# A four-layer graph network in one launch: attribute products cut in pieces, setup loads reordered, one layer's gathers changed from 5 to 4 or 5 a batch

## The edit

- The 101 attribute products are cut into pieces of 20, 24, 30 and 27: the first two in the setup, the third where all were, the last behind layer 1's linear product. The attributes are loaded in two parts, the first 44 stacks early; the 18 loads of weights are issued by ScalarE and not by SyncE.
- VectorE's setup is reordered, and `onehot8` is laid out with the tiles innermost, so that it is written contiguously and read with a stride.
- Layer 1's first one-hots are made in layer 0's `collect`, while TensorE transposes.
- In layer 2 batches fetch 4 or 5 tiles in turn by DMA, before 5 each. So 9 tiles of lookups a batch are stored in layer 0, not 8, and layer 2 loads them in parts of 5 and 3 or 4. Layer 2's first loads are issued earlier.

```diff
+PIECES = [(0, 20), (20, 44), (44, 74), (74, STACKS)]
+PIECE_BANK = [4, 4, 5, 4]
-BY_DMA = {0: (4, 4), 2: (5, 5), 3: (6, 6)}
+BY_DMA = {0: (4, 4), 2: (4, 5), 3: (6, 6)}
-HALF = 4
+HALF = 5
-        onehot8 = sb("onehot8", [P, TILES, W], bf16)
+        onehot8 = sb("onehot8", [P, W, TILES], bf16)
...
@@ SyncE
-            w = [(l0_w[:], a["L0_gnn_weight"].partition_broadcast(P)),
...
-                sp.dma_start(dst, src).then_inc(loaded["weights"], 16)
+            early = PIECES[1][1]
+            sp.dma_start(attr[:, 0:early, :], a["attr_stacks"][:, 0:early, :]).then_inc(loaded["attr0"], 16)
...
             def load_half(b, q, h):
-                lo, hi = ((0, HALF), (HALF, KEPT))[h]
-                sp.dma_start(lookup[:, q, :, lo * P:hi * P], kept(b, lo, hi)).then_inc(half_loaded[h][q], 16)
+                n = PICKS[2][q]
+                lo, hi = ((0, HALF), (HALF, n))[h]
+                sp.dma_start(lookup[:, q, :, lo * P:hi * P], kept(b, KEPT - n + lo, KEPT - n + hi)).then_inc(half_loaded[h][q], 16)
...
-            sp.dma_start(attr[:, 0:last, :], a["attr_stacks"]).then_inc(loaded["attr"], 16)
+            sp.dma_start(attr[:, early:last, :], a["attr_stacks"][:, early:last, :]).then_inc(loaded["attr1"], 16)
...
+            with sp.If_eq(is_far, 0):
+                load_first_halves()
             sp.wait_ge(cat_ready, 3)
             sp.dma_start(tables["rows2"].rearrange("(h p) d -> p h d", p=P), x).then_inc(rows_saved[2], 16)
...
@@ ScalarE
+            for dst, src in w:
+                nc.scalar.dma_start(dst, src).then_inc(loaded["weights"], 16)
...
+            def take_scores(first, last):
+                lo, hi = PIECES[first][0] * STACK, min(PIECES[last][1] * STACK, TILES)
+                act.wait_ge(attr_filled, last + 1)
+                nc.scalar.copy(attr_score[:, lo:hi], psum[:, PIECE_BANK[last], 0:hi - lo]).then_inc(attr_scored, 1)
+            take_scores(0, 1)
...
@@ VectorE
             for k in range(W - 1):
-                V.tensor_scalar(onehot8[:, :, k], offset, float(k), None, ALU.is_equal)
+                V.tensor_scalar(onehot8[:, k, :], offset, float(k), None, ALU.is_equal)
...
             def collect(layer):
...
                 dve.sem_inc(spread_ready, 1)
+                if layer == 0:
+                    for q in range(2):
+                        dve.wait_ge(lookup_saved[q], 16 * TURNS)
+                    dve.wait_ge(iota_done, 3)
+                    make_onehots(0, 0)
                 dve.wait_ge(sums_ready, layer + 1)
...
@@ TensorE
+            def score_piece(k):
+                for g in range(*PIECES[k]):
+                    n, at = min(STACK, TILES - g * STACK), STACK * (g - PIECES[k][0])
+                    if k == 1:
+                        at += STACK * PIECES[1][0]
+                    last = nc.tensor.matmul(psum[:, PIECE_BANK[k], at:at + n], attr[0:n * D, g, :], attr_w[0:n * D, 0:n], start=True, stop=True)
+                last.then_inc(attr_filled, 1)
...
+            pe.wait_ge(scores_w_ready, 1)
+            pe.wait_ge(loaded["attr0"], 16)
+            score_piece(0)
             pe.wait_ge(types_ready, 1)
             codes(1, type90)
+            score_piece(1)
...
             scatter(0)
-            pe.wait_ge(loaded["attr"], 48)
-            pe.wait_ge(scores_w_ready, 1)
-            for g in range(STACKS):
-                n, at = min(STACK, TILES - g * STACK), ATTR_AT + g * STACK
-                last = nc.tensor.matmul(flat[:, at:at + n], attr[0:n * D, g, :], attr_w[0:n * D, 0:n], start=True, stop=True)
-            last.then_inc(attr_filled, 1)
+            pe.wait_ge(loaded["attr1"], 48)
             pe.wait_ge(attr_scored, 1)
+            score_piece(2)
             scatter(1)
...
             last.then_inc(filled, 1)
+            score_piece(3)
             scatter(2)
```

More of the change, by code:

```diff
@@ L60 @@
 TURN_AT = {2: 128, 3: 256}
-ATTR_AT = 512 * 6
 COL_GROUPS, GROUP_COLS = 4, 32
-HALF = 4
+HALF = 5
 OUT_COLS = [PARTS * D, PARTS * D + 1, D, 2 * D]
@@ L255, in gnn_kernel @@
         cleared = sem("cleared")
-        loaded = {n: sem(f"loaded_{n}") for n in ("dst", "src", "first", "w", "types", "attr", "weights")}
+        loaded = {n: sem(f"loaded_{n}") for n in ("dst", "src", "first", "w", "types", "attr0", "attr1", "weights")}
         iota_done = sem("iota_done")
@@ L358, in gnn_kernel @@
         GATES = -(-HI // 8)
-        order = ["wrel", "bounds", "codes0_0", "codes0_1", "score_w", "score_wide", "codes1_0", "codes1_1"]
+        order = ["bounds", "codes0_0", "codes0_1", "wrel", "score_w", "score_wide", "codes1_0", "codes1_1"]
         order += [f"l1_xpose{g}" for g in range(XPOSE)] + ["l1_linear"]
@@ L381, in turned, with slot_onehot @@
             return flat[:, 0:5 * 512].rearrange("p (b c) -> p b c", b=5)[:, :, 0:5 * c].rearrange("p b (h c) -> p b h c", h=5)
+        def slot_onehot(b):
+            return onehot8[:, :, bass.ds(b * T, T)].rearrange("p w t -> p t w")
         def band_of(q, t):
@@ L483, in send_rest, with load_first_halves @@
                     keep_lookup(BATCHES - 2 + q, q)
-            def load_halves():
+            def load_first_halves():
                 for q in range(2):
@@ L490, in load_halves @@
                         load_half(q, q, h)
+            def load_halves():
                 with sp.Fori(0, TURNS - 1) as i:
@@ L515, in _ @@
             top, last = (WHOLE - FULL_STACKS * STACK) * D, FULL_STACKS
-            sp.dma_start(attr[:, 0:last, :], a["attr_stacks"]).then_inc(loaded["attr"], 16)
-            sp.dma_start(attr[0:top, last, :], a["attr_top"]).then_inc(loaded["attr"], 16)
-            sp.dma_start(attr[top:top + D, last, 0:LAST], a["attr_tail"]).then_inc(loaded["attr"], 16)
+            sp.dma_start(attr[:, early:last, :], a["attr_stacks"][:, early:last, :]).then_inc(loaded["attr1"], 16)
+            sp.dma_start(attr[0:top, last, :], a["attr_top"]).then_inc(loaded["attr1"], 16)
+            sp.dma_start(attr[top:top + D, last, 0:LAST], a["attr_tail"]).then_inc(loaded["attr1"], 16)
             save_codes(1)
@@ L679, in body @@
                         nc.scalar.copy(msg[:, q, 0:by_dma[q], :], rows[:, q, 0:by_dma[q], 0:D]).then_inc(rows_copied, 1)
-                        nc.scalar.copy(scored8[:, q, :, 0:W], onehot8[:, bass.ds(b * T, T), :]).then_inc(onehot_ready[layer], 1)
+                        nc.scalar.copy(scored8[:, q, :, 0:W], slot_onehot(b)).then_inc(onehot_ready[layer], 1)
                     if following:
@@ L686, in body @@
                         nc.scalar.copy(band[:, q, :].rearrange("p (t c) -> p t c", c=BAND)[:, :, 0:W],
-                                       onehot8[:, bass.ds(b * T, T), :]).then_inc(onehot_ready[layer], 1)
+                                       slot_onehot(b)).then_inc(onehot_ready[layer], 1)
                         act.wait_ge(rest_ready[layer], b + 1)
@@ L757, in root @@
                 nc.scalar.activation(var[:], var[:], ACT.Sqrt, bias=eps[:], scale=1.0 / D).then_inc(std_ready, 1)
-            evacuate("wrel", wrel_rows[:], bank("wrel")[0:RELS, 0:D * D], wrel_out, 1)
+            act.wait_ge(cleared, 1)
+            w = [(l0_w[:], a["L0_gnn_weight"].partition_broadcast(P)),
+                 (l0_self[:], a["L0_gnn_self_loop_weight"].partition_broadcast(P)),
+                 (l1_w[0:D, :], a["W_rT"]), (l1_w[D:2 * D, :], a["W_lT"]),
+                 (l1_b[:], a["L1_gnn_b_l"].partition_broadcast(P)),
+                 *[(emb[k * D:(k + 1) * D, :, 0:D], a["L2_gnn_edge_embT"]) for k in range(PARTS)],
+                 (emb_rows[:], a["L2_gnn_edge_emb"]),
+                 (gate_w[0:D, 0:2 * D], a["w_hhT"][:, 0:2 * D]), (gate_w[0:D, 3 * D:4 * D], a["w_hhT"][:, 2 * D:3 * D]),
+                 (gate_w[D:2 * D, 0:3 * D], a["w_ihT"]),
+                 (b_ih[:], a["L2_gnn_b_ih"].partition_broadcast(P)), (b_hh[:], a["L2_gnn_b_hh"].partition_broadcast(P)),
+                 (ws[:], a["L3_gnn_Ws"]), (waT[:], a["WaT"]), (compT, a["w_compT"]), (bases, a["bases"])]
+            assert len(w) == 18
+            for dst, src in w:
+                nc.scalar.dma_start(dst, src).then_inc(loaded["weights"], 16)
             def codes_out(k):
@@ L770, in codes_out @@
                 act.sem_inc(emptied[fill_no[f"codes{k}_1"] % 3], 1)
-            for k in range(2):
-                codes_out(k)
+            codes_out(0)
+            evacuate("wrel", wrel_rows[:], bank("wrel")[0:RELS, 0:D * D], wrel_out, 1)
+            codes_out(1)
+            def take_scores(first, last):
[3 more added lines that the diff above has]
+            take_scores(0, 1)
             act.wait_ge(far_ready, 1)
@@ L780, in _ @@
             root(1)
-            act.wait_ge(attr_filled, 1)
-            nc.scalar.copy(attr_score[:], flat[:, ATTR_AT:ATTR_AT + TILES]).then_inc(attr_scored, 1)
+            take_scores(2, 2)
             feed(1)
+            act.wait_ge(iota_done, 3)
             transpose_out("l1", 2 * D, 0)
             root(2)
+            take_scores(3, 3)
             feed(2)
```

(50 more changed lines are left out.)

## What the kernel has to compute

```python
ei = (src, dst)
# layer 0: weighted sum over the edges
out = segment_sum(x[src] * edge_weight[:, None] * weight, dst) + x * self_loop_weight
x = norm(x + clip(x + out, 0, 1))
# layer 1: mean over the edges, two linear maps
x = norm(x + mean_by_dst(x[src]) @ W_l.T + b_l + x @ W_r.T)
# layer 2: a 16x16 matrix for each of 8 edge types, then a GRU cell
m = segment_sum(einsum('emh,eh->em', edge_emb[edge_type_8], x[src]), dst)
x = norm(x + gru(m, x, w_ih, w_hh, b_ih, b_hh))
# layer 3: a 16x16 matrix for each of 90 relations, times a score of source, edge attributes and target
e = concat([x[src] @ Ws.T, edge_attr_16 @ Ws.T, x[dst] @ Ws.T]) @ Wa.T
x = norm(x + segment_sum(einsum('ei,eio->eo', x[src], W_rel[edge_type_90]) * e, dst))
```

## The kernel as it stood

| | |
|---|---|
| median of 3 runs | 1729.51 us (1721.3 to 1743.66) |
| profiled execution, its own time | 1728.63 us |
| its span in the profile | 1726.4 us |
| mean granted TensorE clock | 0.929 of full |
| TensorE matmul busy | 1504.7 us, 87% of the span |
| VectorE busy | 1290.3 us, 75% |
| GpSimd busy | 920.3 us, 53% |
| ScalarE busy | 463.3 us, 27% |
| DMA | 305.21 MB, mean 177 GB/s |
| setup, layers 0, 1, 2, 3 | about 0 to 53, 53 to 447, 447 to 693, 693 to 1125, 1190 to 1726 us |

### Its profile

How to read it: one execution, slowest core, us unless ns; L and a number is a source line. 1 busy time by engine, 2 the same in 40 slices (tenths; PEclk the granted TensorE clock), 3 DMA queues, 4 the chain that set the end, 5 groups by cost and what they waited for, 6 DMA issues and landing times.

```text
span 1726.4 us, 75902 instructions
## 1 busy us (share of the span) xinstructions
PE 1504.7 (87%) x31573; PEld 1325.7 (77%) x31573; DVE 1290.3 (75%) x2307; ACT 463.3 (27%) x1313; POOL 920.3 (53%) x941
## 2 busy tenths in 40 slices
PE   0499999999988887699999999976799999999996
PEld 0489989998865555588888888862489888889985
DVE  8579989998459998456555555525589999999997
ACT  0012222222048887123232233324111111111111
POOL 1266666676100000277777777710277777777773
PEclk9899999999669999699999999965699999999997
DMA  2679988987100000676666666607756556655661
GB/s 71 267 249 293 290 271 280 295 289 249 41 1 0 0 0 0 104 224 216 205 201 192 201 196 214 204 3 291 294 168 199 187 182 194 198 186 182 195 198 40
DMA packets 238968, 305.21 MB, mean 177 GB/s; under 512 B 45152, under 2 KB 187216, under 8 KB 238800
## 3 DMA queue, kind: packets, MB, share of 16 engines
q1 hardware_dynamic: 209168, 296.78, 51.1%
q0 software_dynamic: 29760, 7.87, 4.4%
HBM read 202.60 MB, written 101.96 MB: 176 GB/s over the span
## 4 chain that ended last, share of the span: by engine, by line
PE 47%; DVE 16%; DMA 14%; issue 11%; POOL 8%; ACT 2%; SPq 1%; DVEq 1%; ACTq 0%; POOLq 0%; PEldq 0%
PE psum L1402 28%; DMA rows<-rows,row_ring 9%; POOL rows L586 8%; DVE room L1130 7%; PE psum L1415 6%; PE psum L1603 3%; PE psum L1370 2%; DMA rows<-attr 2%; PE psum L1435 2%; PE psum L1430 1%; DMA wide_room<-edge_codes 1%; PE psum L1641 1%; DVE msg L1079 1%; DVE rest L1049 1%; ACT parts L692 1%
## 5 line engine op out<-in xcount | busy, mean ns | idle before, releaser
L586 POOL DMA_INDIRECT rows<-rows,row_ring x682 | 667.3, 978 | 598.4 <-issue 298.1
L1402 PE MATMUL psum<-xparts,room 128*128 128x80 bf16 x22320 | 858.1, 204 | 45.1 <-DVE room L991 18.4
L1402 PEld LDWEIGHTS psum<-xparts,room 128*128 128x128 bf16 x22320 | 826.4, 101 | 73.8 <-issue 52.6
L586 POOL DMA_INDIRECT rows<-in_x,row_ring x248 | 245.2, 989 | 182.9 <-issue 98.0
L1012 DVE TENSOR_TENSOR masked<-psum,in_group 128x720 f32<-128x720 f32 (+2 forms) x186 | 153.0, 823 | 68.7 <-PE psum L1402 52.3
L1130 DVE TENSOR_TENSOR room<-catT,src_codes 128x1792 bf16<-128x1792 f16 x124 | 161.8, 1345 | 38.6 <-PEq L1514 29.8
L991 DVE TENSOR_SCALAR room<-room,block_code 128x1152 bf16<-128x1152 f16 x310 | 160.6, 521 | 13.9 <-DMA room<-edge_codes 13.1
L725 ACT CAST room<-psum 128x1000 bf16<-128x1000 f32 x186 | 157.9, 889 | 38.1 <-PE psum L1523 37.9
L1415 PE MATMUL psum<-wrel_parts,wide_room 90*128 90x256 bf16 x1302 | 152.9, 273 | 0.0
L1415 PEld LDWEIGHTS psum<-wrel_parts,wide_room 90*128 90x128 bf16 x1302 | 122.4, 98 | 25.1 <-issue 11.7
L1049 DVE TENSOR_TENSOR rest<-rows,parts 128x208 f32<-128x208 f32 x62 | 23.5, 378 | 156.8 <-ACT parts L692 155.0
(11 more groups left out here) (192 smaller groups left out, 1361.1 us busy)
## 6 DMA issues: line engine op xcount, KB each, us to landing
pick_one_hots<-room SPq DMA_DIRECT2D x62, 1280.0 KB
room<-pick_one_hots SPq DMA_DIRECT2D x124, 640.0 KB
room<-pick_one_hots SPq DMA_DIRECT2D x62, 1120.0 KB
rows<-attr SPq DMA_DIRECT2D x25, 765.0 KB, 8.4
room<-edge_codes SPq DMA_DIRECT2D x62, 288.0 KB
wide_room<-edge_codes SPq DMA_DIRECT2D x62, 224.0 KB
rows<-rows,row_ring POOLq DMA_INDIRECT x682
attr<-in_attr_stacks SPq DMA_DIRECT2D x1, 6400.0 KB, 19.9
```

The source lines that it names most:

```text
L586: nc.gpsimd.indirect_dma_start(rows[:, q, t, 0:width], None, table_of(layer), bass.IndirectOffsetOnAxis(row_ring[:, q, t:t + 1], 0)).then_ ...
L1402: last = nc.tensor.matmul(picked_rows(layer, q)[:, t, :], one_hots[:, q, j, t * P:(t + 1) * P], xparts[:, j, k, :], start=j == 0 and k == ...
```

## On the chip

The edit saved 3.5% of the run time.

| | before | after |
|---|---|---|
| median of 4 runs | 1728.70 us | 1669.77 us (1668.27 to 1671.33) |
| ratio, 95% interval | | 0.9649 [0.9584, 0.9714] |
| profiled execution, its own time | 1728.63 us | 1669.17 us |
| its span | 1726.4 us | 1667.2 us |
| mean granted TensorE clock | 0.929 | 0.941 |

The account below looks back on a forecast made before the run. It took TensorE's attribute block to hold the layer 0-1 passage, TensorE's pace layer 0, and GpSimd's gathers layer 2. Terms -32 - 12 + 7 - 12 + 3 = -46 us gave 1684 us, 8 in 10 between 1662 and 1706.

Parts of the forecast that it names:

- the forecast was that 32 us go: Between layers 0 and 1: the 43.20 us block shrinks to a 30-product piece of 12.8 us, taking 32 us off.
- VectorE's norm and parts need about as long as the piece: Between layers 0 and 1: VectorE's norm and making of parts need about as long as the 12.8 us piece of 30.
- Setup was foreseen at -12: Setup: contiguous one-hot writes save 9.6 us, the attribute load no longer precedes the first store whole; 12 us off.
- a contiguous pass at 0.59 us: Setup: a contiguous one-hot write was priced at 0.59 us against 1.80 with a stride; eight save 9.6 us.
- The early pieces: Setup: the 44 early attribute products were to fall into TensorE's idle time.
- The step that failed: Layer 0: stores grow by an eighth, a batch moves 1.79 MB instead of 1.63; 7 us on.
- the other side that the prediction named: Layer 0, if DMA were already at its limit at 292 GB/s: 6.14 us a batch instead of 5.6, 34 us more.
- Layer 2 was foreseen at -12: Layer 2: GpSimd's gathers fall from 6.74 to 6.07 us a batch, TensorE needs about 6.5; 12 us off.
- TensorE's term: Layer 2: TensorE, with 7.5 more matmuls of 36 to 39 ns, needs about 6.5 us a batch.
- lose 17 us were it bound by TensorE: Layer 2, other side: if TensorE bound it, the layer would lose 17 us; with layer 0's loss, ending near 1738 us.
- The last piece was put at 0: Behind layer 1's linear product: the piece of 27 (11.6 us) hides beside norm and the lookups' load; 0 us.
- Layer 3's strided reads: Layer 3: strided reads of the small one-hots add 3 us.

## Review

### Why the prediction held, and which step missed

The forecast was 1684 us, between 1662 and 1706; the kernel took 1669.77, so the direction and the range were right, but 13 of the 59 us were not foreseen. The largest miss is layer 0, with 8 us; setup, layer 2 and the passage between layers 0 and 1 each gave 2 to 3 us more than foreseen, and layer 3 cost 3 us more.

- **Main cause: most of the attribute products left the path between layers 0 and 1.** They stood there as one block of 101 products, 43.20 us; the forecast was that 32 us go, as 30 products stay. The stage from layer 0's end to the end of layer 1's linear product went from 265.5 to 231.2 us, -34.3. With the block put back alone the stage grew by 31.0 us and the kernel from 1669.77 to 1690.47 us. The other 3.3 us of the stage fit the first one-hots, now made while TensorE transposes: with them late again the stage was 3.4 us longer, though that kernel's total didn't show it (1668.59 us). That VectorE's norm and parts need about as long as the piece was right: they, with the clearing of `spread` and the one-hots behind them, and not the piece, are in the chain now.
- **Setup was foreseen at -12 and gave -15.2 us**, by the start of the first whole batch of picks, 82.81 and 67.66 us. Eight one-hot writes at a step of 16 bytes took 14.4 us and take 3.9 contiguously; with that layout put back alone the first batch started 10.4 us later. The prediction priced a contiguous pass at 0.59 us, from one with fp32 output; with bf16 output it took 0.49. Some 5 us are left for the reordered loads: the attribute load no longer stands whole ahead of the first store, which SyncE issued in 11.00 us and now issues in 5.12. No run put this back alone. The early pieces were taken to fall into TensorE's idle time; they cost about 2 us, for without them the first batch started 2.3 us earlier, at a chain of lookups, store and codes' transfer that was nearly as long. On the strided writes, the Trainium skill ("SBUF — State Buffer", section "Door 1: The DMA port swizzle", the note on cachelines) says that SBUF has lines of 16 bytes and that each access to a new line pays. This case's trace agrees in kind, with 1.80 us for a bf16 pass at a step of 16 bytes, 1.15 at 10 bytes and 0.49 contiguous; that the lines alone make the difference is not shown.
- **The step that failed: layer 0 was to lose 7 us to its larger stores.** From the first whole batch to the last it took 347.8 us, before 349.1. The prediction saw 292 GB/s and a batch's 1.63 MB growing to 1.79, and took 7 us on, a part of the 34 us that DMA at its limit would have cost. But TensorE, and not the transfers, set the pace: it was busy all of an 80 us stretch in both traces, while 292 and then 318 GB/s went through. With 9 tiles kept instead of 8 a partition's store became one contiguous run, and packets in 80 us fell from 13199 to 5880, which the prediction didn't ask about; that this was needed is not shown. With 5 gathers a batch put back, so that 8 tiles are stored again, the stretch up to layer 0's end took 425.6 us, and with 9 tiles, in the kernel with the last attribute piece left out, 425.9: the larger store costs nothing that can be seen. So the other side that the prediction named, DMA at its limit for 34 us more, did not come.
- **Layer 2 was foreseen at -12 and gave -15.2 us in the traces**, 14.0 at the median when 5 and 5 gathers were put back. The mechanism was right: GpSimd with 5 gathers filled 6.72 us a batch, and with 4.5 TensorE sets the pace at 6.32, below the foreseen 6.5. The miss is TensorE's term: 6.5 was taken from its busy time before, in stretches where it still waited for others; its chain now shows batches of 6.0 and 6.6 us in turn, 6.3 in the mean. The prediction also said that layer 2 would lose 17 us were it bound by TensorE; it is bound by TensorE now, and still gained.
- **The last piece was put at 0 and costs about 3 us**: it takes 11.63 us, while norm and parts are done after 8.7. Without it picks and gathers started 3 us earlier. The prediction weighed it against norm and the load of the stored lookups, which took 5.61 us of that path before; but the change moves that load ahead. The two cancel and hid the cost: from the end of the linear product to the first pick it was 11.2 us before and is 11.5.
- **Layer 3's strided reads were put at +3 us**; layer 3 grew by 6.1, and with the contiguous layout put back it took 503.5 us against 504.0 to 507.7 in the kernels with strided reads. ScalarE's read went from 273 to 369 ns and VectorE's from 267 to 328. So the foreseen size is about right, and the rest is within the spread.

What stays open: kernels that differ by one edit also differ by up to 5 us in stages that the edit doesn't touch, so of two totals that differ by less than that only the stage tells. Setup and layer 0 took 430.7 us in the changed kernel and 425.9 with the last piece left out, with the same code there, and the granted clock accounts for most of this. In both traces TensorE stands still for 3 to 4 us at two places inside layer 0. In the changed kernel (3.89 and 3.12 us) the granted clock then fell to its lower level, 1.2 of 2.4 GHz, for a while: its mean was 0.86 from 233 to 245 us and 0.80 from 395 to 410, and a batch of 135 picks took 6.57 us. With the last piece left out (2.94 and 2.88 us) it stayed at 1.00, and such a batch took 5.00. Over 12 and 15 us that is an estimate of 1.7 and 3.0 us lost, 4.7 of the 4.8. Why the stops differ in length, and why the clock fell behind one and not the other, was not tried.

### What to carry to other kernels

Work with no consumer until late is best cut to fit the idle time of its engine at several passages; price each piece by what else bounds that passage (here VectorE's norm and parts, 8.7 us), and not by the engine's idle share. When two engines bound a layer within some per cent of each other, an alternating split (4 and 5) can take one of them off the path, here from 6.72 to 6.32 us a batch; look at what the split does to the transfers' packets, not only to their bytes. A layout that speeds up one large write slows down each small read: count both sides, here 10.4 us in setup against about 3.5 in the last layer.

### What of the hardware was not expected

- The granted clock that is printed for the first 56 us is no reading: the changed kernel's trace has no entry of the clock before 56.3 us, and 1.00 is printed there. TensorE started 62 picks from 52.1 to 56.1 us and 117 from 57 to 61 us, without a pause in either, so in the first it went at about half the pace. The attribute products right ahead of that stretch, 24 in 10.05 us in setup, 0.42 us each, are thus no measurement at the higher level; the piece of 30 took 12.97 us, 0.43 each, at a granted clock of 0.50. What these products take at the higher level no run here shows.
- Kernels with 5 gathers in every batch of layer 2 spread more: their runs go from 1713.01 to 1743.66 us (before) and from 1669.93 to 1689.66 (5 and 5 put back in the changed kernel), while the changed kernel keeps between 1668.27 and 1671.33 us. But with 4 and 5 gathers and the early pieces left out the runs also go from 1663.59 to 1675.99 us, and of each kernel one run was profiled: that the gathers make the spread is not shown.
